# Opening of an eight-core two-layer attention and expert kernel: input loads, query halves and relative groups in another order

## The chip, the cores and the metric

The kernel runs on the 8 cores of one Trainium2 chip. Every core computes 64 of the 512 query positions of each of the four batches (256 token rows in all), and needs all keys and values, which each core computes for itself. The metric is the time on the device of the slowest core, in microseconds (us).

The engines of a core are named as the profile names them: PE (TensorE, matmul), PEld (its weight loads), DVE (VectorE), ACT (ScalarE), POOL (GpSimd), SP (SyncE, which here issues nearly all DMAs). Each runs its own instructions in the order written and waits for others through semaphores. "PEclk" is the granted clock of TensorE as a share of full speed: 1.00 is 2.4 GHz, 0.50 is 1.2 GHz.

## The reference, cut to what matters

```python
x = x + tanh(g_xattn[0]) * L0_xattn(layernorm(x), ctx, ctx, ...)   # 16 heads of 16, relative positions
x = x + tanh(g_ffn[0])   * L0_ffn(layernorm(x), Wr, Wi, Wo)        # 8 experts, 2 chosen, linear
x = x + tanh(g_xattn[1]) * L1_xattn(layernorm(x), ctx, ctx, mask)
x = x + tanh(g_ffn[1])   * L1_ffn(layernorm(x), ...)               # attention across the batch, 8 gelu experts
# L0_xattn:
scores = einsum('bhld,bhmd->bhlm', qh + r_w_bias, kh) * scale
rel    = einsum('bhld,hpd->bhlp', qh + r_r_bias, pos_enc @ r_kernel) * scale
scores = scores + rel_shift(rel) - causal * NEG
out    = softmax(scores) @ vh @ Wo.T + bo
```

x is (4, 512, 256), ctx is (4, 512, 256); all is float32. All of the change lies in the first layer's attention, in the work before and between its first scores.

## The kernel before, in words

**One list of steps.** The function `schedule()` writes one list of steps, STEPS. Each engine walks through the same list and issues its own part of every step, so that the list is the order on every engine, SP's DMA queue included. A step is a tuple such as ("keys", n, half).

**Units.** The first layer's attention has 32 units u = 0..31: one unit is two heads of one batch, 128 partitions (64 queries x 2 heads) by 512 keys. Four units (PAIRS) make a group, eight (SLOTS) a batch. The steps ahead of the first unit are the *prelude*. After it `attend()` lays out the units: a group of scores, then for each unit its sum with the relative part and the minimum on DVE (line 1269), its exponentials on ACT (1048), its transposes on PE (798, "turn_p") with their copy on ACT (936), and once per group the product with the values (813, "weigh"). `fillers` spreads other steps (keys, values, later weights) over the eight units of a batch; `beside` hangs steps to single units.

**The prelude.** x is normalized (DVE, POOL), transposed ("turn_x"), and multiplied with wq into "queries"; PE runs seven warm-up matmuls before and three between. "query_parts" and "query_rest" split the queries into a high and a low part: n = 0 are the queries for the relative part, n = 1 those for the scores, each in two halves of the heads. A half takes DVE (1241, two instructions), ACT (1004) and DVE (1249). "positions" (PE 738, ACT 977, DVE 1218) makes the position keys of a half. "split_weights" and "split_context" split weights and a batch of the context: the high part on ACT (1026, 1032), the low part on POOL (649, 685; for the second layer's weights on DVE). "keys" (PE 770) and "values" (PE 783) need both parts of the context of their batch.

**The relative part.** "relative_group" g computes four units in banks 1 to 4 (PE 721 and 728). "relative" u copies unit u out of its bank into the buffer rel: even units on ACT, odd ones on DVE (line 946). Two units make a set r. SP writes a set to DRAM (595, two DMAs) once both of its units are copied, and "skewed" r reads it back row by row shifted (611, two DMAs) into skew, which the units' scores need. Four groups (eight sets) lie in the prelude. "write_negs" writes the masked ends of the scratch sets 4 to 7.

**The context.** Batch b of the context is one load of 512 KB ("load_context", line 533). Batches 0 and 1 are loaded at the start of SP's queue, batch 2 right after the first four negs writes, batch 3 at unit 0. "split_context" 2 is hung to unit 0: on ACT it stands ahead of the exponentials of unit 0.

Of the kernel before, what the change touches and what calls it, by code (L numbers as in the profile page):

```python
# [15 lines left out]
ACT = mybir.ActivationFunctionType  # L16
AX = mybir.AxisListType

P = 128
# [3 lines left out]
E, TOP = 8, 2  # L23
# [8 lines left out]
SLOTS = KC * PAIRS  # L32
# [3 lines left out]
MORE_WARM_UPS = 3  # L36
# [12 lines left out]
TAIL = SPAN - CORES  # L49
# [26 lines left out]
def chunked(w):  # L76
    return w.rearrange("(c p) n -> p c n", p=P)
# [3 lines left out]
def schedule():  # L81
    def both(kind, n):
        return [(kind, n, half) for half in range(2)]

    def relative_group(q):
        return [("relative_group", q)] + [("relative", PAIRS * q + p) for p in range(PAIRS)]

    s = [("stats", 0, ALL), ("norm", 0, ALL), ("pair_queries", 0), ("pair_positions",), ("turn_x", 0, ALL), ("warm_up",), ("queries", 0, ALL)]
    s += [("split_weights", 0, 0), ("query_parts", 0, 0), ("query_rest", 0, 0), ("positions", 0), ("split_context", 0), ("split_weights", 0, 1),
          ("query_parts", 0, 1), ("query_rest", 0, 1), ("positions", 1)]  # L90
    s += [("load_context", 2), ("load_wk",)]
    s += relative_group(0) + [("query_parts", 1, 0), ("query_rest", 1, 0)] + relative_group(1)
    s += [("query_parts", 1, 1), ("query_rest", 1, 1), ("skewed", 0), ("skewed", 1), ("split_context", 1)]
    s += both("keys", 0) + relative_group(2) + [("skewed", 2), ("skewed", 3), ("write_negs",)] + both("values", 0) + relative_group(3)

    fillers = {0: both("keys", 1) + both("values", 1) + both("keys", 2) + both("values", 2),
               1: [("load_weights",), ("add_bias",)] + both("keys", 3) + both("values", 3) + [("pair_queries", 1), ("split_weights", 1, 0), ("split_weights", 1, 1)]
                  + both("keys", 4),
               2: [("fold", e) for e in range(E)],
# [174 lines left out]
def program(nc, io, out):  # L274
# [5 lines left out]
    with stack:  # L280
# [244 lines left out]
        def _(sp):  # L525
# [3 lines left out]
            sp.dma_start(wq[:, :, :], chunked(io["L0_WqT"])).then_inc(wq_loaded[0], 16)  # L529
            sp.dma_start(wk[:, :, :], chunked(io["L0_WkT"])).then_inc(wk_loaded[0], 16)  # L530

            def load_context(b):
                sp.dma_start(ctx[:, :, b * L:(b + 1) * L], chunked(io["ctx_T"])[:, :, b * L:(b + 1) * L])\
                  .then_inc(ctx_loaded[b], 16)
# [3 lines left out]
            load_context(1)  # L538
            sp.dma_start(bv[:, :], io["L0_bv"]).then_inc(bv_loaded, 16)

            def write_negs(sets):
                for i in sets:
                    sp.dma_start(shifted_rows(i, L, TAIL), bcast(negs[:, :], [[0, ROWS], [1, TAIL]])).then_inc(negs_written[i // SETS], 16)

            sp.wait_ge(negs_set, 1)
            write_negs(range(SETS))

# [140 lines left out]
        def _(pe):  # L688

            pe.wait_ge(negs_set, 1)  # L690
            for _ in range(WARM_UPS):
                pe.matmul(bank[7][:, 0:TAIL], negs[:, 0:P], negs[:, :], start=True, stop=True)
            for step in STEPS:
                kind = step[0]
                if kind == "warm_up":
                    for _ in range(MORE_WARM_UPS):
                        pe.matmul(bank[7][:, 0:TAIL], negs[:, 0:P], negs[:, :], start=True, stop=True)
# [226 lines left out]

        def on_vector(u):

            return u % 4 == 0 and B * SLOTS <= u < BESIDE
# [11 lines left out]
        def keep_relative(eng, step):  # L939
            u = step[1]  # L940
            r = u // ROWS
            if r >= SETS:
                eng.wait_ge(rel_written[r % SETS], 16 * SPANS * (r // SETS))
            wait_filled(eng, step)
            to, src = rel[r % SETS][:, u % ROWS, :], psum(step)[:, :]
            ins = eng.activation(to, src, ACT.Copy) if u % 2 == 0 else eng.tensor_copy(to, src)
            ins.then_inc(drains(step), 1)

        @block.scalar
        def _(act):  # L950
# [6 lines left out]
            for step in STEPS:  # L957
# [82 lines left out]
                elif kind == "relative" and step[1] % 2 == 0:  # L1040
# [59 lines left out]
        def _(dve):  # L1100
# [54 lines left out]
            for step in STEPS:  # L1155
# [46 lines left out]
                elif kind == "relative" and step[1] % 2 == 1:  # L1202
# [270 lines left out]
```

## Time and profile before

| what | value |
|---|---|
| median of 3 runs | 305.19 us (304.71 to 310.95) |
| the profiled execution | 304.71 us, span of its slowest core 302.9 us |
| busy share, slowest core | PE 85%, PEld 66%, DVE 59%, ACT 52%, POOL 8% |
| spans of the eight cores | 296.0 to 302.9 us |
| mean granted clock of PE, slowest core | 0.931 |
| DMA busy share, 40 to 80 us | 0.99 to 1.00 |

The page shows the span of the slowest core, core 6. Times in the rows below are from the start of that span; the profiled execution's own time is 1.8 us longer than the span. A row of the timeline says when a run of equal instructions began, how long it lasted, the engine, the line of the kernel, output and input, the count, and in brackets how long the engine had been idle before it and who released it.

### The profile page before, as it was taken

The page shows a single profiled execution, that of the slowest core. Times are in us where ns is not written, and L with a number is a line of the kernel's source. Part 1 is how long each engine was busy: PE and PEld are TensorE (multiplying, and loading weights), DVE is VectorE, ACT ScalarE, POOL GpSimd, SP SyncE. Part 2 cuts the span into 40 slices and gives each one's busy share as a digit, 9 for nine tenths or more (in the row PEclk, how much of TensorE's full clock was granted, in tenths as well). Part 3 has the DMA queues.
Part 4 walks back from the last instruction along what each step waited for, and adds up shares of the span by engine and source line. Part 5 has one row for each costly group of instructions (what it writes and reads, how often), then busy time and mean ns, then how long its engine had stood idle before and what let it go on. Part 6 is the DMA issues. An engine that isn't in the chain of part 4 may idle for free.

```text
span 302.9 us, 5816 instructions; the slowest of 8 cores (296.0 to 302.9 us)
## 1 busy us (share of the span) xinstructions
PE 258.8 (85%) x2068; PEld 198.4 (66%) x2068; DVE 179.1 (59%) x479; ACT 158.6 (52%) x331; POOL 24.1 (8%) x39
## 2 busy tenths in 40 slices
PE   6769899989669987969978687888777799899995
PEld 5636677867448776849866567565454367777885
DVE  1267667657354748363757574887755898451233
ACT  1364457736547464427845345768526765553330
POOL 1541230300000100010010010010011100100000
PEclk9595999979979999998999797999959799999999
DMA  6986999999967923000041039993000000000000
GB/s 156 300 205 157 246 236 289 234 192 314 246 148 184 254 73 128 2 0 2 0 164 59 0 78 322 260 357 100 2 0 0 4 0 0 2 0 17 0 2 17
DMA packets 28683, 35.96 MB, mean 119 GB/s; under 512 B 2800, under 2 KB 20848, under 8 KB 28528
## 3 DMA queue, kind: packets, MB, share of 16 engines
q1 hardware_dynamic: 27920, 34.81, 42.0%
q10 hardware_dynamic: 736, 0.79, 0.9%
q8 instruction: 17, 0.28, 0.4%
q14 instruction: 10, 0.08, 0.1%
HBM read 27.01 MB, written 8.59 MB: 117 GB/s over the span
## 4 chain that ended last, share of the span: by engine, by line
PE 55%; DVE 19%; issue 7%; ACT 6%; DMA 5%; SPq 5%; POOL 2%; DVEq 0%; ACTq 0%
PE bank L907 8%; PE bank L886 8%; PE bank L783 6%; PE bank L798 5%; PE bank L791 5%; PE bank L770 4%; PE bank L721 4%; PE bank L849 3%; DVE probs L1269 3%; PE bank L892 2%; DMA wv<-in_L_WvT 2%; PE bank L813 2%; PE bank L857 2%; PE bank L759 2%; DMA x<-in_x 2%
## 5 line engine op out<-in xcount | busy, mean ns | idle before, releaser
L1048 ACT ACTIVATE probs<-probs,small 128x512 f32<-128x512 f32 x64 | 46.0, 719 | 8.5 <-DVE small L1269 8.4
L798 PE MATMUL bank<-const,probs 128*128 128x128 f32 x256 | 39.9, 284 | 4.1 <-ACT turned_p L936 3.3
L936 ACT ACTIVATE turned_p<-bank 128x352 f32<-128x352 f32 (+1 forms) x58 | 30.0, 519 | 18.1 <-PE bank L798 17.9
L798 PEld LDWEIGHTS bank<-const,probs 128*128 128x128 f32 x256 | 30.1, 144 | 12.9 <-ACT probs L1048 5.9
L1269 DVE CUSTOM_DVE_ANT_0 probs<-bank,skew 128x512 f32<-128x512 f32 x32 | 20.8, 687 | 7.2 <-PE bank L721 7.0
L1269 DVE CUSTOM_DVE_ANT_0 probs<-bank,mask_f 128x512 f32<-128x512 f32 x32 | 21.7, 689 | 4.5 <-PE bank L721 4.2
L783 PE MATMUL bank<-wv_high,ctx_high 128*128 128x256 f32 x64 | 19.9, 310 | 2.9 <-DVE attended L1288 2.6
L721 PE MATMUL bank<-keys,query 32*128 32x512 f32 x192 | 19.1, 441 | 3.2 <-DVE small L1269 2.2
L1394 DVE SCALAR_TENSOR_TENSOR xp<-bank,small,xp 128x256 f32<-128x256 f32 x16 | 7.7, 482 | 20.3 <-PE bank L907 20.2
L813 PE MATMUL bank<-turned_p,values 128*32 128x128 f32 (+2 forms) x512 | 16.0, 268 | 3.8 <-ACT turned_p L936 3.8
L783 PE MATMUL bank<-wv_low,ctx_high 128*128 128x256 f32 x64 | 18.6, 291 | 0.0
L783 PE MATMUL bank<-wv_high,ctx_low 128*128 128x256 f32 x64 | 18.6, 290 | 0.0
L671 POOL TENSOR_SCALAR small<-small 128x1 f32<-128x1 f32 (+1 forms) x11 | 2.4, 218 | 197.3 <-DVE small L1163 197.3
L721 PE MATMUL bank<-pos_parts,rel_query 32*128 32x512 f32 x96 | 13.6, 475 | 4.8 <-DVE pos_parts L1218 2.7
L791 PE MATMUL bank<-wo,wi 128*128 128x256 f32 x64 | 16.8, 408 | 1.0 <-DVE folded_low L1310 1.0
L813 PEld LDWEIGHTS bank<-turned_p,values 128*32 128x32 f32 x512 | 12.7, 113 | 7.1 <-issue 6.8
L770 PE MATMUL bank<-ctx_high,wk_high 128*128 128x512 f32 x32 | 15.1, 473 | 1.8 <-issue 1.0
L886 PE MATMUL bank<-w,xT 128*128 128x512 f32 x32 | 16.5, 643 | 0.0
L783 PEld LDWEIGHTS bank<-wv_high,ctx_high 128*128 128x128 f32 x64 | 12.7, 199 | 4.7 <-DVE attended L1288 3.3
L1075 ACT ACTIVATE hidden<-bank 128x512 f32<-128x512 f32 x16 | 9.6, 598 | 11.2 <-PE bank L886 11.1
L907 PE MATMUL bank<-w,hiddenT 128*128 128x256 f32 x64 | 15.2, 380 | 0.0
L791 PEld LDWEIGHTS bank<-wo,wi 128*128 128x128 f32 x64 | 12.4, 204 | 4.3 <-issue 2.7
(162 smaller groups left out, 567.4 us busy)
## 6 DMA issues: line engine op xcount, KB each, us to landing
w<-in_w SPq DMA_DIRECT2D x16, 512.0 KB, 10.1
scr_rel<-rel SPq DMA_DIRECT2D x16, 256.0 KB, 4.2
skew<-scr_rel SPq DMA_DIRECT2D x16, 256.0 KB, 5.5
ctx<-in_ctx_T SPq DMA_DIRECT2D x4, 512.0 KB, 10.3
scr_rel<-rel SPq DMA_DIRECT2D x16, 128.0 KB, 3.8
skew<-scr_rel SPq DMA_DIRECT2D x16, 128.0 KB, 4.1
wi<-in_L_WiT SPq DMA_DIRECT2D x8, 256.0 KB, 5.0
wo<-in_L_Wo SPq DMA_DIRECT2D x8, 256.0 KB, 6.5
```

What stands on the lines that cost most here:

```text
L721: mm = pe.matmul(psum(unit_step)[:, :], left[quarter(p), half, lefts, columns], right[quarter(p), half, rights, :], start=(i == 0), stop=( ...
L770: mm = pe.matmul(to[:, :], w[:, c, half * P:(half + 1) * P], rows[:, c, b * L:(b + 1) * L], start=(c + i == 0), stop=(c == KC - 1 and i == ...
L783: mm = pe.matmul(to[:, k * D:(k + 1) * D], rows[:, c, at:at + P], w[:, c, :], start=(c + i == 0), stop=(c == KC - 1 and i == len(terms) - 1))
L791: mm = pe.matmul(to[:, half * D:(half + 1) * D], wi[e % 4][:, c, half * P:(half + 1) * P], wo[e % 4][:, c, :], start=(c == 0), stop=(c == ...
L798: mm = pe.transpose(to[:, at - first:at + size], probs[u % 6][:, k * P:(k + 1) * P], const[:, C_IDENT:C_IDENT + P])
L813: pe.matmul(to[rows, first:P], values[b][:, k, at:at + 2 * DH], turned_p[(PAIRS * g + p) % 6][:, start:start + size], start=(k == 0), stop ...
L886: mm = pe.matmul(to[:, :], rows[:, c, tokens], w[:, e, c, :], start=(c + i == 0), stop=(c == KC - 1 and i == len(terms) - 1))
L907: mm = pe.matmul(to[:, 0:D], rows[:, f, :], w[:, f, :], start=(f + i == 0), stop=(f == F // P - 1 and i == len(terms) - 1))
L936: ins = eng.tensor_copy(to, src) if on_vector(u) else eng.activation(to, src, ACT.Copy)
L1048: act.activation(probs[u % 6][:, :], probs[u % 6][:, :], ACT.Exp, bias=bias, scale=-1.0, accum_out=acc).then_inc(exp_done, 1)
L1075: act.activation(hidden[e % 2][:, :], psum(step)[:, :], ACT.Gelu).then_inc(drains(step), 1)
L1269: dve.tensor_tensor_reduce(probs[u % 6][:, :], psum(step)[:, :], other, 1.0, MOST, ALU.add, ALU.min, to).then_inc(drains(step), 1)
```

## The change

1. SP waits for x to have landed before it loads wk, the context of batch 0 and wv. The context of batch 1 is loaded after the first four negs writes, where batch 2 was; batch 2 is loaded at the end of the prelude, after the second four negs writes.
2. Both halves of the queries for the relative part come before the positions; the relative groups 0 and 1 come right after each other and ahead of the keys of batch 0 and of the queries for the scores. Each "skewed" of the sets 0 and 1 moves behind one half of those queries.
3. Up to unit 15 ScalarE keeps three of four relative results, VectorE one.
4. The second layer's wk is loaded at unit 8 instead of in the prelude, and the other loads, the bias and the fillers of batch 1 move along by up to a unit. The second layer's wv is split in the middle of the folds instead of at unit 14, and its wk is split at unit 14 instead of 13.
5. Four warm-up matmuls instead of three in the second stretch, and bank 6 instead of 7 for all of them.

```diff
-MORE_WARM_UPS = 3
+MORE_WARM_UPS = 4
...
-    s += [("split_weights", 0, 0), ("query_parts", 0, 0), ("query_rest", 0, 0), ("positions", 0), ("split_context", 0), ("split_weights", 0, 1),
-          ("query_parts", 0, 1), ("query_rest", 0, 1), ("positions", 1)]
-    s += [("load_context", 2), ("load_wk",)]
-    s += relative_group(0) + [("query_parts", 1, 0), ("query_rest", 1, 0)] + relative_group(1)
-    s += [("query_parts", 1, 1), ("query_rest", 1, 1), ("skewed", 0), ("skewed", 1), ("split_context", 1)]
-    s += both("keys", 0) + relative_group(2) + [("skewed", 2), ("skewed", 3), ("write_negs",)] + both("values", 0) + relative_group(3)
+    s += [("split_weights", 0, 0), ("query_parts", 0, 0), ("query_parts", 0, 1), ("query_rest", 0, 0), ("positions", 0), ("query_rest", 0, 1),
+          ("split_context", 0), ("positions", 1)]
+    s += relative_group(0) + relative_group(1) + [("split_weights", 0, 1)] + both("keys", 0)
+    s += [("query_parts", 1, 0), ("query_rest", 1, 0), ("skewed", 0)] + relative_group(2)
+    s += [("query_parts", 1, 1), ("query_rest", 1, 1), ("skewed", 1)] + both("values", 0) + [("split_context", 1)]
+    s += relative_group(3) + [("skewed", 2), ("skewed", 3), ("write_negs",), ("load_context", 2)]
...
-               1: [("load_weights",), ("add_bias",)] + both("keys", 3) + both("values", 3) + [("pair_queries", 1), ("split_weights", 1, 0), ("split_weights", 1, 1)]
+               1: [("load_wk",), ("load_weights",), ("add_bias",)] + both("keys", 3) + both("values", 3) + [("pair_queries", 1), ("split_weights", 1, 0)]
                   + both("keys", 4),
-               2: [("fold", e) for e in range(E)],
+               2: [("fold", e) for e in range(E // 2)] + [("split_weights", 1, 1)] + [("fold", e) for e in range(E // 2, E)],
...
             sp.dma_start(wq[:, :, :], chunked(io["L0_WqT"])).then_inc(wq_loaded[0], 16)
+            sp.wait_ge(x_loaded, 16)
             sp.dma_start(wk[:, :, :], chunked(io["L0_WkT"])).then_inc(wk_loaded[0], 16)
...
-            load_context(1)
...
             write_negs(range(SETS))
+            load_context(1)
...
+        def kept_by_scalar(u):
+
+            return u % 4 < 3 if u < SLOTS * 2 else u % 2 == 0
...
-            ins = eng.activation(to, src, ACT.Copy) if u % 2 == 0 else eng.tensor_copy(to, src)
+            ins = eng.activation(to, src, ACT.Copy) if kept_by_scalar(u) else eng.tensor_copy(to, src)
```

**SP's queue at the end of the prelude, before.** rel_62 to rel_65 are the buffers of the sets 0 to 3 modulo 4, skew_79 to skew_82 those they are read back into. The single ctx load is batch 3 of the context, bo a bias.

```order
L611 DMA skew_81<-scr_rel 64x2x256
L611 DMA skew_81<-scr_rel 64x2x512
L611 DMA skew_82<-scr_rel 64x2x256
L611 DMA skew_82<-scr_rel 64x2x512
L543 DMA scr_rel<-negs 64x4x248 x4
L595 DMA scr_rel<-rel_64 32x4x256
L595 DMA scr_rel<-rel_64 32x4x512
L595 DMA scr_rel<-rel_65 32x4x256
L595 DMA scr_rel<-rel_65 32x4x512
L533 DMA ctx<-in_ctx_T 128x2x512
L557 DMA bo<-in_L_bo 128x256
```

The same place of SP's queue in the change:

```order
L596 DMA scr_rel<-rel_64 32x4x256
L596 DMA scr_rel<-rel_64 32x4x512
L596 DMA scr_rel<-rel_65 32x4x256
L596 DMA scr_rel<-rel_65 32x4x512
L612 DMA skew_81<-scr_rel 64x2x256
L612 DMA skew_81<-scr_rel 64x2x512
L612 DMA skew_82<-scr_rel 64x2x256
L612 DMA skew_82<-scr_rel 64x2x512
L543 DMA scr_rel<-negs 64x4x248 x4
L534 DMA ctx<-in_ctx_T 128x2x512 x2
L558 DMA bo<-in_L_bo 128x256
```

The writes of group 3's sets now stand ahead of the skewed reads and the negs, and two context loads, batches 2 and 3, stand behind all of them.

**ACT from the keys of batch 0 to the first exponentials, before.** rel is the copy of a relative result, keys_49 and keys_50 are batches 0 and 1, and the last ctx_high is the split of the context of batch 2.

```order
L1004 ACTIVATE query<-query_f_123 128x512
L1032 ACTIVATE ctx_high<-ctx 128x2x512
L977 ACTIVATE keys_49<-bank,biases 128x512 x2
L946 ACTIVATE rel_62<-bank 128x512
L946 ACTIVATE rel_63<-bank 128x512
L946 ACTIVATE rel_64<-bank 128x512
L946 ACTIVATE rel_65<-bank 128x512
L977 ACTIVATE keys_50<-bank,biases 128x512
L1032 ACTIVATE ctx_high<-ctx 128x2x512
L1048 ACTIVATE probs_67,small<-probs_67,small 128x512
```

The same place of ACT in the change:

```order
L982 ACTIVATE keys_49<-bank,biases 128x512 x2
L1009 ACTIVATE query<-query_f_123 128x512
L951 ACTIVATE rel_62<-bank 128x512 x2
L951 ACTIVATE rel_63<-bank 128x512
L1009 ACTIVATE query<-query_f_123 128x512
L1037 ACTIVATE ctx_high<-ctx 128x2x512
L951 ACTIVATE rel_64<-bank 128x512 x2
L951 ACTIVATE rel_65<-bank 128x512
L982 ACTIVATE keys_50<-bank,biases 128x512
L1037 ACTIVATE ctx_high<-ctx 128x2x512
L1053 ACTIVATE probs_67,small<-probs_67,small 128x512
```

Both halves of the score queries and the split of batch 1 now stand between the copies of groups 2 and 3, and three copies stand where there were two; the split of batch 2 is still the last instruction ahead of the first exponentials.

## Rows read from the trace of the kernel before

**Rows 1.** Page, the chain that ended last, by engine.

```profile
PE 55%; DVE 19%; issue 7%; ACT 6%; DMA 5%; SPq 5%; POOL 2%; DVEq 0%; ACTq 0%
```

**Rows 2.** Timeline, core 6, prelude and first units: start, length, engine, line, [idle].

```profile
10.30 2.68 PE L697 MATMUL bank<-negs 128*128 128x248 f32 x6
16.04 0.99 DVE L1241 TENSOR_SCALAR query_f<-bank,small 128x256 f32<-128x256 f32 x2 [3.59 <-PE bank L759]
17.07 0.63 ACT L1004 ACTIVATE rel_query<-query_f 128x512 fp32r<-128x512 f32 x1 [3.99 <-DVE query_f L1241]
18.25 1.05 ACT L1032 ACTIVATE ctx_high<-ctx 128x1024 fp32r<-128x1024 f32 x1
19.37 0.96 PE L721 MATMUL bank<-pos_parts,rel_query 32*128 32x512 f32 x12
22.99 2.79 PE L721 MATMUL bank<-pos_parts,rel_query 32*128 32x512 f32 x12 [2.66 <-DVE pos_parts L1218]
33.23 0.69 DVE L1225 TENSOR_TENSOR values<-bank,bv 128x512 f32<-128x512 f32 x1
35.65 1.08 ACT L946 ACTIVATE rel<-bank 128x512 f32<-128x512 f32 x2 [3.23 <-PE bank L728]
41.15 0.71 ACT L1048 ACTIVATE probs<-probs,small 128x512 f32<-128x512 f32 x1
44.79 0.60 PE L798 MATMUL bank<-const,probs 128*128 128x128 f32 x4
```

**Rows 3.** Timeline of SP's queue, core 6: issues, with the time they took.

```profile
33.24 2.81 SPq L595 DMA_DIRECT2D scr_rel<-rel  x4
36.15 3.17 SPq L611 DMA_DIRECT2D skew<-scr_rel  x4
39.36 2.87 SPq L543 DMA_DIRECT2D scr_rel<-negs  x4
45.43 0.60 SPq L533 DMA_DIRECT2D ctx<-in_ctx_T  x1
```

**Rows 4.** DMA issues of batch 3 (issued 45.43) and batch 2 (11.10): us to landing.

```profile
ctx<-in_ctx_T SPq DMA_DIRECT2D x1, 512.0 KB, 7.4
...
ctx<-in_ctx_T SPq DMA_DIRECT2D x1, 512.0 KB, 10.9
```

**Rows 5.** Windows: busy PE, PEld, DVE, ACT, POOL, then PEclk, DMA share, GB/s.

```profile
23.00:24.00 1.00, 1.00 (x3) 0.53 (x3) 1.00 (x2) 0.00 (x0) 0.41 (x1) 0.50 0.00 0
28.00:29.00 1.00, 1.00 (x4) 0.79 (x3) 0.48 (x2) 0.48 (x1) 0.00 (x0) 0.50 0.71 166
...
87.00:88.00 1.00, 1.00 (x12) 0.40 (x8) 0.00 (x0) 0.00 (x0) 0.00 (x0) 0.57 0.95 175
90.00:91.00 1.00, 1.00 (x5) 0.86 (x4) 0.22 (x2) 0.00 (x0) 0.00 (x0) 0.72 0.95 248
```

**Rows 6.** Core 6 around unit 14: the chain that ended last, then the timeline.

```profile
76.01 6.29 DMA wv<-in_L_WvT
...
76.31 1.11 ACT L1026 ACTIVATE wk_high<-wk 128x512 fp32r<-128x512 f32 x1
77.52 1.07 DVE L649 TENSOR_TENSOR wk_low<-wk,wk_high 128x512 fp32r<-128x512 f32 x1 [1.45 <-ACT wk_high L1026]
78.14 0.72 ACT L1048 ACTIVATE probs<-probs,small 128x512 f32<-128x512 f32 x1
78.69 0.47 PE L770 MATMUL bank<-ctx_high,wk_high 128*128 128x512 f32 x1 [1.01 <-issue]
82.32 0.63 ACT L1026 ACTIVATE wv_high<-wv 128x512 fp32r<-128x512 f32 x1 [3.36 <-DMA wv<-in_L_WvT]
85.92 0.79 PE L813 MATMUL bank<-turned_p,values 128*32 128x128 f32 x29 [3.79 <-ACT turned_p L936]
```

**Rows 7.** Timeline: the first work on x, core 6 and then core 2.

```profile
6.22 0.43 DVE L1162 BATCH_NORM_STATS2 small<-x 128x6 f32<-128x256 f32 x1 [6.22 <-DMA x<-in_x]
...
4.15 0.43 DVE L1162 BATCH_NORM_STATS2 small<-x 128x6 f32<-128x256 f32 x1 [4.15 <-DMA x<-in_x]
```

More of the change, by code:

```diff
@@ L691, in _ @@
             for _ in range(WARM_UPS):
-                pe.matmul(bank[7][:, 0:TAIL], negs[:, 0:P], negs[:, :], start=True, stop=True)
+                pe.matmul(bank[6][:, 0:TAIL], negs[:, 0:P], negs[:, :], start=True, stop=True)
             for step in STEPS:
@@ L696, in _ @@
                     for _ in range(MORE_WARM_UPS):
-                        pe.matmul(bank[7][:, 0:TAIL], negs[:, 0:P], negs[:, :], start=True, stop=True)
+                        pe.matmul(bank[6][:, 0:TAIL], negs[:, 0:P], negs[:, :], start=True, stop=True)
                 if kind not in FILLS:
@@ L1039, in _ @@
                     act.activation(xT_high[:, :, at], xT[1][:, :, at], ACT.Copy).then_inc(xT_high_ready, 1)
-                elif kind == "relative" and step[1] % 2 == 0:
+                elif kind == "relative" and kept_by_scalar(step[1]):
                     keep_relative(act, step)
@@ L1201, in _ @@
                     dve.tensor_copy(in_order(rk_pairs[:, :, :]), by_pair(rk[:, :, :])).then_inc(positions_paired, 1)
-                elif kind == "relative" and step[1] % 2 == 1:
+                elif kind == "relative" and not kept_by_scalar(step[1]):
                     keep_relative(dve, step)
```

## The prediction

> **What bounds the kernel now.** I read the page first, then the chain that ended last, then the timeline of the prelude and of units 8 to 16, and last SP's queue. In the page the reader sees that no single engine fills the span, and the chain runs through PE for about half of it [rows 1]; so what counts in each stage is which wait ends last. In the prelude PE is not it: it does group 0 of the relative part at 19.37 and then sits idle for 2.66 us until DVE has the second half of the positions, and does group 1 from 22.99 in 2.79 us, where group 0 took 0.96 [rows 2]. The difference in length is the clock: it stood at 0.50 in each of the six slices from 23 to 29 us [rows 5]. The second place is unit 14: ACT stands at the split of wv for 3.36 us until a load lands, and PE then waits 3.79 us for ACT's copy [rows 6]. The third thing to see is SP's queue: from 33.24 to 42.2 it issues one DMA after the other without a pause [rows 3], so what is put behind something in this queue is late by all of it.
>
> **The change, part by part.** I use the profiled execution: 304.71 us for a span of 302.9, 0.5 us below the median of the runs, 305.19.
>
> *Start.* The added wait moves wk and the rest from 2.2 us to about 6.3, behind x [rows 7]. The weights and batch 0 are used from some 17 us on, so the wait alone costs nothing; that cover is gone only if a load takes over 10.9 us, the longest context landing shown [rows 4]. The fourth warm-up matmul adds a third to a stretch of 2.68 us [rows 2], that is 0.9 us of PE at half clock ahead of the queries. Against that x and wq may land up to 1 us earlier, with less behind them. I take 0 for both together: the queries are ready for DVE at 16.04 as before.
>
> *Both query halves first.* DVE now makes four pieces, two times 0.99, to 18.0 [rows 2]; ACT splits both (0.63 each, to 18.7), keeps the first positions (0.6) to 19.3, splits the context (1.05) to 20.4 and keeps the second positions to 20.95. DVE follows each with 0.69 us: the first positions are whole at 20.0, the second at 21.6. Group 0 runs from 20.1 to 21.1, 0.8 us later than before. Group 1 can begin at 21.7, but needs three banks that ACT empties at 0.54 each (1.08 for two), to 22.8; it is done at 23.8, at full clock since PE was idle for under 1 us. Before it was done at 25.8. So 2 us are won here.
>
> *What ACT gives back.* The keys of batch 0 take PE 3.2 us more, to 27.0. From there the chain is ACT and DVE in turn: keys 0.7 and 0.7, query 0.99 on DVE, 0.63 on ACT, to 30.1. Only then come ACT's three copies of group 2 (1.6), to 31.7; the second query half (0.99 of it on DVE, then ACT 0.63), the split of batch 1 (1.05) and the three copies of group 3 (1.6) bring ACT to about 35.8. Before, the last copies of ACT were done at 36.73. Of 2 us one is left.
>
> *Context batch 2.* This is the large term. Before it was issued at 11.10 and landed at 22.0 [rows 4], far ahead of its use. Now SP reaches it only behind four writes, four skewed reads and four negs writes, and the four writes need the copies of group 3, so they cannot begin before 35.3 (the first set's two copies). Their issues took 2.81, 3.17 and 2.87 us, with 0.3 us between [rows 3]: the load is issued at 44.4. To landing I bound it by 7.4 and 10.9 us [rows 4]; the first is batch 3, in this very place of the queue, the second is from the full opening. It is nearest to the first, but two context loads now stand together, so I take 8.2: landed at 52.6. ACT reaches the split of batch 2 at about 39 and stands there for 13 us. The split takes 1.05, so the exponentials of unit 0 begin at 53.6 instead of 41.15 [rows 2]. Nothing else can start the units: the copies that free the banks stand behind it.
>
> How much of these 12.4 us reaches the end? Before, PE turned unit 0 at 44.79, 2.8 us after its exponentials had been done, since it was busy with group 4 and values. This work now falls into the wait. PE turns unit 0 at 54.4, 9.6 us later. It has then been idle for about 10 us, so its clock falls. At half clock it lost 3.0 us from 23 to 29, and 1.7 us from 87 to 91 (0.43 + 0.5 + 0.5 + 0.28) [rows 5]; I take 2.4. Sum: +12.0. No cover takes it back, as PE is the busiest engine in the units.
>
> *The later weights.* wv's split leaves unit 14: ACT no longer waits 3.36 us [rows 6]. But wk's split moves from unit 13 into the same place. Before, it ran at 76.31 for 1.11, its low part on DVE at 77.52 for 1.07, and PE began the keys of batch 4 at 78.69, after 1.01 us of waiting. Now ACT does the exponentials of 78.14 first (with their reading of the sum to 78.6), then wk to 79.7, DVE to 80.8, PE starts at 80.9, 2.2 us later. The keys take 2.9 us, to 83.8; then comes one turn of 0.44 and ACT's copy of 0.45, and PE weighs at 84.9 instead of 85.92. Gain 1.0. Were the keys ready at once it would be 3.1 and the clock's 1.7; so the bounds are 1.0 and 4.8, and I take 1.0, since each step has its row. wv's two splits (0.63 on ACT, 0.69 on DVE) are hidden by the folds, which are PE's; without that cover they cost 1.3. wk's load goes out behind the skewed reads of unit 8 and is used five units later.
>
> Sum: 304.71 + 12.0 - 1.0 = **315.7 us**. The 1 us won in the prelude is in it already: it sets when SP comes to batch 2.
>
> **The rivals.**
> *A. x lands early on every core and PE's clock never falls in the opening.* Cores with x at 4.15 instead of 6.22 [rows 7] have their PE at work 2 us earlier, before the clock falls. If the wait for x gives all cores this, the whole prelude, SP's writes and batch 2 move forward by 3.3 us (2.1 from x, the rest from half clock): 315.7 - 3.3 = 312.4. For it: less is in flight beside x. Against it: core 2 had x at 4.15 with the very queue that gave core 6 6.22. The Trainium skill, page "DMA: Bandwidth & Descriptors", section "Queues, rings and completion order", says that on each DMA engine descriptors are consumed in ring order, and that SP and ScalarE each own a ring on the same engines; by that rule what is issued behind x does not hold it up, r_kernel from ScalarE does and still will, and this rival's gain would be 0. No row here settles it.
> *B. Batch 2 is not late.* The other side: if its load lands before ACT comes to its split at about 39, there is no stall. For that SP would have to issue it by 31.6 (39 - 7.4), before the copies exist that the writes ahead of it wait for. Should SP's queue be so much faster than its rows that the wait is only a few us, the time would be 304.71 - 1.0 (unit 14) - 1.0 (prelude) = 302.7: no change, not slower. It is decided by whether the load lands before 39.
> *C. The units catch up.* ACT's copies and exponentials of units 1 to 3 run close together after the stall, the clock stays up, and unit 14 gives its full 4.8: 304.71 + 9.6 - 4.8 = 309.5.
> *D. The load is as slow as in the opening,* 10.9: 315.7 + 2.7 = 318.4.
>
> **How the numbers follow.** The forecast has a chance of 0.48, A 0.20, B 0.08, C 0.12, D 0.12. The range reaches from below C to above D: 308 to 319.5; it leaves out B and a tail at each end. 2% is 6.1 us, about what a measurement of this kernel can tell from no change, so slower begins at 311.3. Slower: 0.48 + 0.12 and most of A, 0.14, 0.74 in all; within 2%: the rest of A, most of C and B, 0.21; faster: 0.05, if B holds and unit 14 gives more.
>
> **What would show it.** ACT idle for some 13 us ahead of the split of batch 2, released by the load of ctx; that load issued at about 44; the first exponentials near 53 to 54; PE idle for about 10 us before its first turn of probabilities, at clock 0.50 after it; group 1 done near 23.8 at full clock; no wait for wv at unit 14, but PE waiting some 3 us for wk. A first exponential before 45 would refute the sum, and so would a queue in which the context goes out before the writes of group 3.

## The result and the profile after

The changed kernel takes 317.05 us (median of 4 runs, 314.51 to 319.83) against 307.04 us for the kernel before on the same chip: a ratio of 1.032, 95% interval 1.018 to 1.047. It is slower; the interval does not exclude that it is by less than 2%. The profiled execution took 314.51 us, with a span of 312.7 us on core 1, and the cores' spans are 306.6 to 312.7 us, where they were 296.0 to 302.9. Medians here and below are over all runs; a ratio leaves out the slow runs, in most of which one die shows a lower clock than the other.

The page, chain that ended last, by engine and then by line (answers to [rows 1]):

```profile
PE 59%; DVE 16%; issue 8%; DMA 6%; ACT 4%; SPq 3%; POOL 2%; DVEq 0%; ACTq 0%
PE bank L908 8%; PE bank L887 7%; PE bank L771 7%; PE bank L784 6%; PE bank L799 6%; PE bank L722 5%; PE bank L792 4%; DVE probs L1274 3%; DMA ctx<-in_ctx_T 3%; PE bank L850 2%; PE bank L814 2%; PE bank L893 2%; DMA x<-in_x 2%; PE bank L858 2%; DVE small L1167 1%
```

A context load is in this chain with 3% of the span. The timeline of core 1 in the prelude and the first units (answers to [rows 2, 7]; start, length, engine, line, count, idle before and releaser) shows where:

```profile
7.31 0.43 DVE L1167 BATCH_NORM_STATS2 small<-x 128x6 f32<-128x256 f32 x1 [7.31 <-DMA x<-in_x]
16.75 1.90 DVE L1246 TENSOR_SCALAR query_f<-bank,small 128x256 f32<-128x256 f32 x4 [4.96 <-PE bank L760]
20.62 0.97 PE L722 MATMUL bank<-pos_parts,rel_query 32*128 32x512 f32 x12 [0.48 <-issue]
22.39 1.84 PE L722 MATMUL bank<-pos_parts,rel_query 32*128 32x512 f32 x12 [0.79 <-ACT rel L951]
34.01 1.55 ACT L951 ACTIVATE rel<-bank 128x512 f32<-128x512 f32 x3
34.73 2.64 PE L722 MATMUL bank<-keys,query 32*128 32x512 f32 x12 [1.99 <-ACT rel L951]
53.05 1.06 ACT L1037 ACTIVATE ctx_high<-ctx 128x1024 fp32r<-128x1024 f32 x1 [12.09 <-DMA ctx<-in_ctx_T]
54.01 0.71 ACT L1053 ACTIVATE probs<-probs,small 128x512 f32<-128x512 f32 x1
54.86 1.11 PE L799 MATMUL bank<-const,probs 128*128 128x128 f32 x4 [9.28 <-ACT probs L1053]
59.66 0.97 PE L722 MATMUL bank<-keys,query 32*128 32x512 f32 x12
```

ACT stands at the split of batch 2 for 12.09 us and is released by the load; on the eight cores this wait is 11.7 to 13.0 us. SP's queue on core 1 (answers to [rows 3]) and the piece of the chain of waits that begins in it (start, length, what):

```profile
35.54 2.76 SPq L596 DMA_DIRECT2D scr_rel<-rel  x4
38.40 3.04 SPq L612 DMA_DIRECT2D skew<-scr_rel  x4
41.49 2.96 SPq L543 DMA_DIRECT2D scr_rel<-negs  x4
44.49 1.51 SPq L534 DMA_DIRECT2D ctx<-in_ctx_T  x2
```

```profile
37.50 3.32 DMA scr_rel<-rel
...
44.49 8.53 DMA ctx<-in_ctx_T
53.08 0.94 issue
54.01 0.80 ACT probs L1053 x2
```

SP needs 9 us for the twelve entries ahead of the load, most of it the issues themselves. The chain runs through one write of group 3, which was on its way for 3.32 us from 37.50 on, as a skewed read ahead of the load needs what it wrote.

The windows behind the stall, core 1 (from:to, us, busy of PE, PEld, DVE, ACT, POOL, granted clock of PE, DMA share, GB/s); they answer to [rows 5]:

```profile
55.00:56.00 1.00, 0.98 (x4) 0.57 (x4) 0.59 (x1) 1.00 (x3) 1.00 (x1) 0.50 0.00 0
58.00:59.00 1.00, 1.00 (x7) 1.00 (x6) 0.00 (x0) 0.11 (x2) 0.00 (x0) 0.50 0.54 131
59.00:60.00 1.00, 1.00 (x13) 0.80 (x13) 0.69 (x1) 0.24 (x1) 0.00 (x0) 0.85 0.54 125
60.00:61.00 1.00, 1.00 (x14) 0.59 (x7) 0.35 (x1) 0.93 (x3) 0.00 (x0) 1.00 0.92 200
```

PE has been idle for 9.28 us and works at half speed until 59. Last, unit 14 on core 1 (answers to [rows 6]): wv's wait is gone, and PE waits for wk's split instead. PE's row names no releaser, but PE begins 0.1 us after DVE has the low part of wk.

```profile
89.73 1.09 ACT L1031 ACTIVATE wk_high<-wk 128x512 fp32r<-128x512 f32 x1
90.93 1.07 DVE L650 TENSOR_TENSOR wk_low<-wk,wk_high 128x512 fp32r<-128x512 f32 x1 [1.66 <-ACT wk_high L1031]
92.10 0.47 PE L771 MATMUL bank<-ctx_high,wk_high 128*128 128x512 f32 x1 [3.09 <-issue]
```

For all that follows I cut each profiled execution at the starts of ACT's exponentials, numbered 0 to 63, so that "11-15" is the time from the start of number 11 to that of number 15. Each value is the mean over the eight cores, in us (for "before, wv behind unit 18" over cores 4 to 7, for "copies alternate" over cores 0 to 3). The first column is the time from DVE's first piece of the queries to PE's first scores.

```
kernel                                scores  exp 0  7-11  11-15  15-19  19-23  span
before                                  20.5   39.7  12.3   14.9   12.3   14.7  300.1
after                                   19.0   52.4  10.3   15.1   10.7   16.4  309.3
after, no wait for x                    18.6   51.8  10.8   14.7   10.7   16.4  310.6
after, context early                    18.6   39.9  11.2   15.4   10.7   16.4  300.0
 " and weights apart                    19.2   40.3  12.5   14.8   10.7   16.4  300.8
 " and folds in place                   19.0   39.8  11.2   15.3   10.7   15.6  299.7
 " and filled units                     19.2   40.2  11.2   13.2   10.6   15.5  296.6
 " and split behind group 3             18.0   41.0  11.0   14.9   10.7   16.4  300.5
before, context late                    20.5   52.0  11.4   16.2   13.1   14.7  313.8
before, wv in the folds                 20.5   39.4  11.7   12.5   11.0   16.9  297.3
before, wv in the folds, wk later       20.6   39.7  12.2   15.9   10.7   16.4  299.6
before, filled units                    20.7   39.8  11.4   13.6   10.6   14.7  296.0
before, wv behind unit 18               20.6   39.4  11.6   13.2   10.7   14.7  295.9
after, context early, copies alternate  19.3   41.0  10.4   15.0   10.7   16.4  298.3
```

From before to after: +12.7 at the first exponentials, -2.1 in 7-11, +0.2 in 11-15, -1.6 in 15-19, +1.7 in 19-23, -1.6 behind 23, +9.2 at the end (from unrounded values).

A mean hides steps. Core by core, 7-11 takes 12.3 us on all eight cores before and 9.8 (five cores) or 11.1 (three) after. In "before, wv in the folds" (run e5 below), whose schedule is the kernel before's up to there, it takes 10.8 on four cores, 12.4 on three and 13.7 on one. In the changed kernel the three cores with 11.1 are those whose granted clock fell between 68 and 80 us: what is missing to 1.00 in the windows of 1 us adds up to 1.7 us on each of them, and to nothing on the five with 9.8. So a difference of under 1 us between two means of one stage can be a clock that fell on more cores, and not the edit. 19-23 has no such steps before and after (14.7 and 16.4 on every core).

### The profile page after: what moved, and what is told of

It is laid out like the page before. It is cut to its first block, busy times and chain, and to the rows that moved or that the text cites. A ratio compares the mean times of both kernels' runs of the same rounds, so it can differ in the third digit from the quotient of the medians.

```text
span 312.7 us, 5820 instructions; the slowest of 8 cores (306.6 to 312.7 us)
## 1 busy us (share of the span) xinstructions
PE 259.1 (83%) x2070; PEld 199.0 (64%) x2070; DVE 175.9 (56%) x475; ACT 160.9 (51%) x335; POOL 24.2 (8%) x39
## 4 chain that ended last, share of the span: by engine, by line
PE 59%; DVE 16%; issue 8%; DMA 6%; ACT 4%; SPq 3%; POOL 2%; DVEq 0%; ACTq 0%
PE bank L908 8%; PE bank L887 7%; PE bank L771 7%; PE bank L784 6%; PE bank L799 6%; PE bank L722 5%; PE bank L792 4%; DVE probs L1274 3%; DMA ctx<-in_ctx_T 3%; PE bank L850 2%; PE bank L814 2%; PE bank L893 2%; DMA x<-in_x 2%; PE bank L858 2%; DVE small L1167 1%
## 5 line engine op out<-in xcount | busy, mean ns | idle before, releaser
L799 PE MATMUL bank<-const,probs 128*128 128x128 f32 x256 | 41.2, 289 | 13.4 <-ACT probs L1053 9.3
L799 PEld LDWEIGHTS bank<-const,probs 128*128 128x128 f32 x256 | 31.0, 148 | 23.1 <-ACT probs L1053 15.4
L941 ACT ACTIVATE turned_p<-bank 128x352 f32<-128x352 f32 (+1 forms) x58 | 30.0, 519 | 19.3 <-PE bank L799 19.1
L784 PE MATMUL bank<-wv_high,ctx_high 128*128 128x256 f32 x64 | 20.4, 319 | 2.9 <-DVE attended L1293 2.6
L771 PE MATMUL bank<-ctx_high,wk_high 128*128 128x512 f32 x32 | 16.2, 507 | 3.9 <-issue 3.1
L1223 DVE SCALAR_TENSOR_TENSOR keys<-bank,biases,keys 128x512 fp32r<-128x512 f32 x8 | 6.0, 750 | 21.1 <-ACT keys L982 21.1
L792 PE MATMUL bank<-wo,wi 128*128 128x256 f32 x64 | 15.3, 384 | 1.0 <-DVE folded_low L1315 1.0
L722 PEld LDWEIGHTS bank<-keys,query 32*128 32x128 f32 x192 | 9.9, 189 | 9.6 <-DVE small L1274 3.9
L1080 ACT ACTIVATE hidden<-bank 128x512 f32<-128x512 f32 x16 | 9.6, 598 | 11.2 <-PE bank L887 11.1
L771 PE MATMUL bank<-ctx_high,wk_low 128*128 128x512 f32 x32 | 14.9, 466 | 0.0
```

Of the source, the lines that this page charges most:

```text
L722: mm = pe.matmul(psum(unit_step)[:, :], left[quarter(p), half, lefts, columns], right[quarter(p), half, rights, :], start=(i == 0), stop=( ...
L771: mm = pe.matmul(to[:, :], w[:, c, half * P:(half + 1) * P], rows[:, c, b * L:(b + 1) * L], start=(c + i == 0), stop=(c == KC - 1 and i == ...
L784: mm = pe.matmul(to[:, k * D:(k + 1) * D], rows[:, c, at:at + P], w[:, c, :], start=(c + i == 0), stop=(c == KC - 1 and i == len(terms) - 1))
L792: mm = pe.matmul(to[:, half * D:(half + 1) * D], wi[e % 4][:, c, half * P:(half + 1) * P], wo[e % 4][:, c, :], start=(c == 0), stop=(c == ...
L799: mm = pe.transpose(to[:, at - first:at + size], probs[u % 6][:, k * P:(k + 1) * P], const[:, C_IDENT:C_IDENT + P])
L941: ins = eng.tensor_copy(to, src) if on_vector(u) else eng.activation(to, src, ACT.Copy)
```

## The experiments

**Batch 2's context, early in the changed kernel and late in the kernel before.**

```diff
 e1, on the changed kernel
-    s += relative_group(3) + [("skewed", 2), ("skewed", 3), ("write_negs",), ("load_context", 2)]
+    s += relative_group(3) + [("skewed", 2), ("skewed", 3), ("write_negs",)]
...
             load_context(1)
+            load_context(2)
 e2, on the kernel before
-    s += [("load_context", 2), ("load_wk",)]
+    s += [("load_wk",)]
...
-    s += ... + both("values", 0) + relative_group(3)
+    s += ... + both("values", 0) + relative_group(3) + [("load_context", 2)]
```

> The changed kernel with one transfer moved: batch 2's context is loaded right behind batch 1's, at about 12.7 us, instead of behind the writes of the end of the prelude. Theory (the stall on this load is the loss): ScalarE's wait of 12 us ahead of this split goes, the first exponentials begin at about 41 instead of 54.0, PE stays busy and keeps its clock at 1.00 ahead of its first turn, and the time is 302 to 305 us, 12 to 13 us below the changed kernel and level with the kernel before. Rival 1 (the new order of the opening or ScalarE's third copy costs time by itself): the wait goes, but over 309 us remain. Rival 2 (the load only hides another late transfer, the writes and skewed reads of group 3): ScalarE still begins its exponentials after 46 us and the time is above 308 us.

> The kernel before with that one transfer moved the other way: batch 2's context is loaded at the end of the prelude, behind the last negs writes, as in the changed kernel; nothing else is changed. Theory: the load is issued at about 45.5 us, lands 8 to 9 us later, the first exponentials begin at about 55 instead of 41.15, and the time is 317 to 319 us, a ratio of about 1.04. Rival 1 (the opening costs the time): 305 to 308 us. Rival 2 (the units catch up most of it): about 310 us.

e1: 305.63 us, just above the 302 to 305 that I expected, ratio to the kernel before 0.996 (0.992 to 1.000). e2: 318.09 us, ratio 1.038 (1.032 to 1.043); its load went out at 44.43, 1 us before I had it, and took 7.43 us. ACT of core 2 in e1, and of core 1 in e2:

```profile
39.50 0.69 ACT L983 ACTIVATE keys<-bank,biases 128x512 fp32r<-128x512 f32 x1 [4.28 <-PE bank L772]
40.09 1.05 ACT L1038 ACTIVATE ctx_high<-ctx 128x1024 fp32r<-128x1024 f32 x1
41.04 0.71 ACT L1054 ACTIVATE probs<-probs,small 128x512 f32<-128x512 f32 x1
```

```profile
51.88 1.06 ACT L1032 ACTIVATE ctx_high<-ctx 128x1024 fp32r<-128x1024 f32 x1 [12.51 <-DMA ctx<-in_ctx_T]
```

The place of this one load accounts for the loss, in both directions: taken back in the changed kernel, 11.4 us go and nothing is left of the slowdown; made in the kernel before, it costs 11.7 us. The other rivals (the new order of the opening, or the third copy, costs time; the load hides another late transfer) would have left over 309 or 308 us in e1.

**The wait for x.**

```diff
 e4, on the changed kernel
-            sp.wait_ge(x_loaded, 16)
```

> The changed kernel without SP's wait for x ahead of its weights, so that the loads of wk, the context and wv are issued from about 2 us on again. Theory (the wait is worth nothing, x is held up by what stands ahead of it or beside it on ScalarE's queue): x lands at 3.2 to 6.6 us as before, and the time is within 1.5 us of the changed kernel. Rival (the wait lets x land early): x lands 1 to 2 us later on several cores, and the time is 2 to 3 us longer.

316.57 us, ratio 1.031 (1.023 to 1.039), as the changed kernel. DVE's first use of x comes in the mean of the cores at 5.20 us with the wait, at 5.35 without it, and at 5.33 in the kernel before; in all three it is between 3.9 and 7.3 from core to core. The wait is worth nothing that can be measured here. The Trainium skill, page "DMA: Bandwidth & Descriptors", section "Queues, rings and completion order", says that each DMA engine takes the descriptors of a ring in their order. By that rule what is issued behind x does not hold it up, and the three numbers agree. What lets one core have x at 4 us and another at 7 is open.

**Where the opening's gain goes.** In e1 the first scores come 1.9 us earlier than before, counted from the queries (18.6 against 20.5), and the first exponentials do not (39.9 against 39.7; from the queries 25.3 against 25.2). PE's first scores, core 6 of before and core 2 of e1, and windows of e1:

```profile
36.39 0.89 PE L721 MATMUL bank<-keys,query 32*128 32x512 f32 x3 [0.86 <-ACT rel L946]
```

```profile
34.39 2.25 PE L723 MATMUL bank<-keys,query 32*128 32x512 f32 x12 [1.99 <-ACT rel L952]
```

```profile
35.00:36.00 1.00, 1.00 (x10) 0.64 (x10) 0.34 (x1) 0.22 (x1) 1.00 (x1) 0.94 0.89 194
36.00:37.00 1.00, 1.00 (x6) 0.43 (x2) 0.69 (x3) 0.00 (x0) 0.20 (x1) 0.50 0.90 169
38.00:39.00 1.00, 1.00 (x4) 0.79 (x3) 0.00 (x0) 0.00 (x0) 0.00 (x0) 0.50 1.03 333
40.00:41.00 1.00, 1.00 (x6) 0.56 (x4) 0.78 (x2) 1.00 (x2) 0.00 (x0) 1.00 0.98 191
```

PE stands for 1.99 us until ACT's copies of group 3 are done; then the clock falls to half, and the scores and the keys of batch 1 that follow take as much longer as had been won. ACT's copy of those keys starts at 39.50, before it was 39.62. This holds on every core: between 30 and 42 us the windows of 1 us miss 1.7 us of full clock on seven cores of e1 and 3.4 on one, and nothing on any core of before. On six cores of e1 the scores come 18.0 us after the queries, where it was 20.4, and 0.5 us of that is still left at the first exponentials (24.6 against 25.1). The other two cores lost clock earlier too (scores at 19.6 and 21.2), and with them the mean gain is gone. Two runs tried to keep the gain:

```diff
 e8, on e1
-both("values", 0) + [("split_context", 1)]
-    s += relative_group(3) + [("skewed", 2), ...
+both("values", 0)
+    s += relative_group(3) + [("split_context", 1), ("skewed", 2), ...
 e9, on e1
-            return u % 4 < 3 if u < SLOTS * 2 else u % 2 == 0
+            return u % 2 == 0
```

> As the run with batch 2's context loaded early, with the split of batch 1's context behind relative group 3 instead of ahead of it. Theory (what the new opening wins is lost at the end of the prelude, where ScalarE's split of 1.05 us stands ahead of its three copies of group 3, PE waits 2 us for them and then does the first scores and keys at clock 0.50): the first scores start 1.0 us earlier, the granted clock from 34 to 39 us stays higher, and the time is 1 to 2.5 us below the run without this edit. Rival (the split is only late in the next step, since the keys of batch 1 need it): within 0.5 us of it.

> As the run of the changed kernel with batch 2's context loaded early, but with the copies of the relative results of units 0 to 15 alternating between ScalarE and VectorE as before, instead of three of four on ScalarE. Theory (what the new opening wins by group 2 is lost at the end of the prelude, partly since ScalarE's third copy is the last of a row): ScalarE's share of group 3 ends 0.5 us earlier, the first exponentials come 0.5 to 1 us earlier, and the time is 0 to 1 us lower. Rival (the third copy takes work off VectorE, which is the later one): the time is 1 us or more higher.

e8: 305.84 us, 1.000 (0.997 to 1.004). e9: 306.40 us, 0.998 (0.992 to 1.004). Both of my theories fell. In e8 the scores do start earlier, by 0.6 us, but the keys now wait for the split, and PE of core 2 runs at half speed from 34 to 40.6 instead of 36 to 39.2; the first exponentials come 1.0 us later than in e1 (from the queries 1.6):

```profile
35.72 0.77 PE L772 MATMUL bank<-ctx_high,wk_high 128*128 128x512 f32 x1 [1.27 <-POOL ctx_low L687]
38.00:39.00 1.00, 1.00 (x4) 0.81 (x3) 0.00 (x0) 0.34 (x1) 0.00 (x0) 0.50 0.82 127
40.00:41.00 1.00, 1.00 (x6) 0.39 (x5) 1.00 (x4) 0.99 (x3) 0.63 (x1) 0.62 0.79 202
```

In e9 the first scores come 0.7 us later than in e1, since DVE now has a second copy to make ahead of them, and the first exponentials 1.1 us later. On the same four cores and from the queries it is 19.3 against 18.0 and 27.0 against 24.6. Two of the four have the scores at 18.5, two at 20.1, so part of this is again the clock. The third copy on ScalarE is thus worth 1 us or more at this place. In the times neither difference can be told from zero.

**The weights of the second layer.** Four runs take apart what the two moved splits do.

```diff
 e5, on the kernel before (e12: the empty entry and the split of wk change places)
-... [("pair_queries", 1), ("split_weights", 1, 0), ("split_weights", 1, 1)]
+... [("pair_queries", 1), ("split_weights", 1, 0), ("nothing",)]
-               2: [("fold", e) for e in range(E)],
+               2: [("fold", e) for e in range(E // 2)] + [("split_weights", 1, 1)] + [("fold", e) for e in range(E // 2, E)],
 e6, on e1
-               2: [("fold", e) for e in range(E // 2)] + [("split_weights", 1, 1)] + [("fold", e) for e in range(E // 2, E)],
+               2: [("fold", e) for e in range(E)],
+    beside[20] += [("split_weights", 1, 1)]
 e11, on the kernel before, with the empty entry of e5
+    beside[18] += [("split_weights", 1, 1)]
```

> The kernel before with only the split of wv for the second layer moved, from unit 14 into the middle of the eight folds, as the changed kernel has it; an empty entry takes its place, so that everything else stays in its unit. Theory: ScalarE's wait of 3.36 us for wv at unit 14 goes and gives some 3.5 us between the exponentials of units 11 and 19, but the folds are shifted by one entry, so that unit 20 has none and unit 23 has two, and PE waits in unit 20: the exponentials of units 19 to 23 take 16.4 us instead of 14.7. Net 1.5 to 2 us below the kernel before, about 304 us. Rival (the prediction's step: the splits are hidden by the folds and cost nothing): 3 to 4 us below it.

> The kernel before with wv's split in the middle of the folds, and the split of wk moved from unit 13 to unit 14 (the empty entry and the split change places), where the changed kernel has it. Theory (the wait for wk at unit 14 takes the place of the one for wv): the exponentials of units 11 to 15 take 14.8 to 15.4 us instead of 12.5, PE waits about 3 us ahead of the keys of batch 4, and the time is 2 to 3 us above the run that has wk's split at unit 13, about 305 us. Rival (the split of wk is hidden at either place): within 0.5 us of that run.

> As the run with batch 2's context loaded early, with one edit: wv's split is attached to unit 20 behind its fold instead of being an entry in the list of folds, so that every unit from 16 to 23 has one fold. Theory (it is the unit without a fold that costs, not the split): the exponentials of units 19 to 23 take 14.7 to 15.0 us instead of 16.4, and the time is 1.5 to 2 us below the run without this edit, 303.5 to 304 us. Rival 1 (the split itself, 0.63 on ScalarE and 0.69 on DVE, holds up the chain): 16.1 us or more remain. Rival 2 (the gain is taken back by a lower clock later): the stage is shorter and the end is not.

> The kernel before with an empty entry in place of wv's split at unit 14, and that split attached to unit 18, behind its fold: all folds stay in their units, and the split stands ahead of the chain of the norm that begins at unit 20. Theory (two things cost in the folds: the shifted fold, 0.8 us, and DVE's part of the split ahead of the norm, 0.9 us): the exponentials of units 19 to 23 take 14.7 us and those of 15 to 19 at most 0.3 us more than with the split in the middle of the folds, so 1.7 to 2.2 us are won against that run, about 300 us. Rival (the split costs its 0.63 us and 0.69 us wherever it stands): at most 1 us is won.

e5: 302.31 us, 0.990 (0.986 to 0.994): 2.4 us won in 11-15 and 1.3 in 15-19, 2.2 lost in 19-23 (16.4 on five cores and 17.7 on three). By the ratio it is 3 us below the kernel before, more than the 1.5 to 2 expected and as much as the rival had, though the loss in 19-23, which the rival denied, is there; 0.6 of the gain lies in 7-11, where nothing was edited. e12: 306.05 us, 1.001 (0.996 to 1.007): 11-15 takes 15.9 us instead of 12.5, so one unit's delay of wk's split takes the gain of 11-15 back, and with it that of the whole run. PE ahead of the keys of batch 4, core 2 of e5 and core 7 of e12:

```profile
77.13 0.47 PE L770 MATMUL bank<-ctx_high,wk_high 128*128 128x512 f32 x1 [1.01 <-issue]
```

```profile
81.28 0.76 PE L770 MATMUL bank<-ctx_high,wk_high 128*128 128x512 f32 x1 [3.08 <-issue]
```

e6: 305.05 us, 0.994 (0.991 to 0.998), the same as e1. Its stage 19-23 went from 16.4 to 15.6, half of what I had expected, and the end did not follow within what can be told. e11: 303.14 us, 0.989 (0.979 to 0.998), stage 19-23 at 14.7. The 1.7 to 2.2 us that I expected it to win on e5 do not show in the time: the ratios are 0.989 and 0.990. In the stage, the runs together show two costs of wv's split in the folds. One is the shifted list: a planner deals the entries out by their number, so with nine entries for eight units, unit 20 has no fold, and PE waits there (core 2 of e1). The other is DVE's half of the split, which stands ahead of the norm of unit 20 (core 1 of e6) and does not with the split at 18 (core 7 of e11):

```profile
99.22 1.10 PE L829 MATMUL bank<-wo,attended 128*128 128x256 f32 x4 [1.61 <-issue]
```

```profile
100.89 0.69 DVE L652 TENSOR_TENSOR wv_low<-wv,wv_high 128x512 fp32r<-128x512 f32 x1 [0.28 <-issue]
103.18 0.44 PE L752 MATMUL bank<-const,xn 128*128 128x128 f32 x2 [1.31 <-DVE xn L1183]
```

```profile
101.71 0.44 PE L750 MATMUL bank<-const,xn 128*128 128x128 f32 x2 [0.46 <-DVE xn L1177]
```

They are 0.8 us (16.4 to 15.6) and 0.9 us (15.6 to 14.7). That they reach the end is not shown.

**No unit from 10 to 15 without work for PE.** e3 first tried to move wk's load and split forward in the list; e7 gives every unit from 10 to 15 a filler, and e10 does the same on the kernel before.

```diff
 e3, on e1 (e7 has the same load of wk)
-    s += relative_group(3) + [("skewed", 2), ("skewed", 3), ("write_negs",)]
+    s += relative_group(3) + [("skewed", 2), ("skewed", 3), ("write_negs",), ("load_wk",)]
-               1: [("load_wk",), ("load_weights",), ...] + both("values", 3) + [("pair_queries", 1), ("split_weights", 1, 0)]
+               1: [("load_weights",), ...] + [("values", 3, 0), ("split_weights", 1, 0), ("pair_queries", 1), ("values", 3, 1)]
 e7, on e6; e10, on the kernel before, with wv at 18
+               1: [("load_weights",), ("add_bias",)] + both("keys", 3) + both("values", 3) + both("keys", 4),
+    beside[12] += [("split_weights", 1, 0)]
+    beside[13] += [("pair_queries", 1)]
```

> As the run with batch 2's context loaded early, and besides the load of wk for the second layer stands at the end of the prelude and its split two units before the keys of batch 4 instead of beside them; the split of wv stays among the folds. Theory (unit 14 of the changed kernel gives back only a part because PE waits 3.1 us for wk there): PE begins the keys of batch 4 without that wait, its clock stays at 1.00 through them, and the time is 3 to 5 us below the run without this edit, about 298 to 301 us. Rival (the wait for wk is only filled by the next one, ScalarE's chain of exponentials being what paces these units): under 1.5 us below it.

> As the run with folds in place, and besides the second layer's keys of batch 4 get a unit each (14 and 15), the split of wk goes behind unit 12, the pairing of wq behind unit 13, and wk is loaded at the end of the prelude, so that no unit from 10 to 15 is without work for PE. Theory (a unit without a filler leaves PE idle for 2 to 3 us and costs its clock behind it): the exponentials of units 11 to 19 take 23 to 24 us instead of 26.1, and the time is 2 to 3 us below the run with folds in place, about 301 us. Rival (as in the run with the weights apart, a wait moves to another unit): under 1 us below it.

> The kernel before, its opening untouched, with the units of the run with filled units (keys of batch 4 in units 14 and 15, wk split behind 12, wq paired behind 13), and wv's split behind unit 18. Theory (the new opening is worth nothing when batch 2's context is early): first exponentials at 39.5 to 40 us in the mean of the cores, as with the new opening (40.2), and 300 to 301 us. Rival (the new opening wins 1 to 2 us): 302 us or more.

e3: 305.48 us, 0.999 (0.996 to 1.003): my expectation fell. The wait of 3.1 us went, but the fillers of units 12 and 13 had no work for PE now, and PE waited there, with the clock at half behind it (core 2, 0.50 from 80 to 83):

```profile
77.68 1.56 PE L723 MATMUL bank<-pos_parts,rel_query 32*128 32x512 f32 x10 [1.86 <-DVE small L1275]
```

e7: 301.18 us, 0.989 (0.983 to 0.995). 11-19 takes 23.8 us, in e6 26.0, as expected. e10: 301.17 us, 0.983 (0.970 to 0.996). It is the best of all kernels here by its ratio and faster than both kernels of this case, though its interval covers e5, e7 and e11. e7 and e10 differ in the opening and in the place of wv's split: 40.2 and 39.8 us to the first exponentials. Up to there the new opening wins nothing.

## Why the prediction was right

The forecast was 315.7 us; the profiled execution took 314.51 and the median is 317.05. Step by step:

- **The wait for x, at 0.** Right (e4). Rival A fell with it: x still lands between 3.9 and 7.3 us.
- **Both halves first.** Forecast: group 1 done 7.8 us after the queries are ready (23.8 from 16.04), at full clock. Measured 7.5 (24.23 from 16.75), on core 1 at a granted clock of 1.00. The full clock did not hold everywhere: on five of the eight cores the scores come 19.5 us after the queries instead of 18.0, and on core 5 the clock was at 0.50 from 23 to 25.
- **"Of 2 us one is left".** Missed. At the first scores 1.5 to 1.9 us are left, more than forecast; at the first exponentials, in the mean of e1, nothing is. The step left out that PE idles for 2 us in front of the scores and then works at half clock (windows of e1). In the changed kernel this cost nothing, since ACT waited for the load anyway.
- **Batch 2.** Forecast: issued at 44.4, 8.2 us to landing, exponentials at 53.6, PE's turn at 54.4. Measured: 44.49, 8.53, 54.01, 54.86, on a core that had x 1.1 us later than the one of before. Rivals B and D fell: the load is late, and not as slow as 10.9.
- **"+12.0" with 2.4 us of lost clock.** The scores of group 1 start at 59.66, before at 47.19 (core 6): +12.5, or +11.8 from the queries, which were 0.7 later on this core. From PE's first turn at 54.86 to 60, 2.2 us of full clock were missing. Right in size.
- **Nothing takes it back.** Missed in part. 7-11 is 2.1 us shorter than before. Of this 1.1 stays in e1, without a stall, where the list of fillers is shifted by one entry; why was not tried. The rest is the step described above: a granted clock that stays up on five cores (core 2 at 1.00 from 69 to 79) and not on three (core 1 at 0.50 from 77 to 79). It is not the catching up after a stall that rival C had, since e8 and e9 have no stall and 9.8 us on four and five cores. What decides on which cores the clock stays up is open.
- **Unit 14, gain 1.0.** The mechanism was right: PE waits 3.09 us for wk, where the wait for wv has gone. The size was near: 11-19 gives 1.4 us, and 1.1 in e1. It also took the keys of batch 4 at 2.9 us; they took 4.3 on core 1, as the clock fell in them.
- **"wv's two splits are hidden by the folds".** Wrong. 19-23 takes 1.7 us more (e6, e11). The prediction named 1.3 us as the price without the cover and did not see that the fold itself, the cover, is moved out of unit 20 by the entry.

So the large term was right and the small ones were off, with opposite signs: +0.7 at the first exponentials (12.7 for 12.0), -2.1 in 7-11, -0.4 in 11-19, +1.7 in the folds and -1.6 behind unit 23. For the last no step of the change has a reason. That part takes 187.2 us in the changed kernel and 188.8 before, and 187.5 to 189.8 in the other kernels, all profiled once. The slowest core came out 1.2 us below the forecast, and the median 1.4 above it, partly by luck: these errors are as large as 2 us each, and they cancel.

## What to carry to other kernels

When a load is moved back in an issuing queue, write down what stands ahead of it and what those entries wait for: here a 512 KB load behind transfers that need the last results of the prelude was 12 us late, and an in-order engine that needed it first held up everything. An earlier start of a chain is worth only what is left behind its next wait: of 2.4 us won on six cores ahead of a 2 us idle of PE, 0.5 us was left in the next stage, as its clock was lower. In a planner that deals list entries out by their number, adding, removing or moving one entry moves all others; put small pieces beside a unit and leave the list of PE's fillers as it is.

## What the runs showed of the hardware that was not expected

- A short idle time of PE was paid almost twice. In e1 (core 2) PE was idle for 1.99 us ahead of the scores, and the granted clock behind it (0.50 from 36 to 39 us) took another 1.7 us; before, with an idle time of 0.86 us in the same place (core 6), the clock stayed at 1.00 on every core. In e8 the scores began 0.6 us earlier than in e1, and the first exponentials came 1.0 us later, with the granted clock at 0.50 from 34 to 40 us (core 2) after three waits of 1.05, 0.57 and 1.27 us among short stretches of work.
- The same stage takes one of a few times on each core, 1.3 to 1.6 us apart, in one and the same execution: 10.8, 12.4 or 13.7 us for 7-11 in e5.
- The arrival of x varies by 3 us between cores (3.9 to 7.3) in the kernel before, in the changed one and without the wait, whatever is issued behind it.
- Two context loads issued together at the end of the prelude took 8.2 to 9.1 us to land, from core to core (median of the two), where a single one in the kernel before took 6.5 to 8.9. In e2, with a pair in the same place, it is 7.0 to 8.1. So it is not shown that standing together is what makes them slower in the changed kernel.
